# Batch 0 of a two-layer conditional kernel: B21 for both row tiles ahead of B22, and another order of the first loads

**Trace summary.** One profiled execution on the slowest core, in us unless ns is written; L12 is line 12 of the kernel. 1 busy time (PEld: TensorE's weight loads), 2 busy tenths in 40 slices (PEclk: granted clock), 3 DMA queues, 4 the chain that ended last, 5 costly groups with the idle time before them and its releaser, 6 DMA issues.

```text
span 402.3 us, 7424 instructions
## 1 busy us (share of the span) xinstructions
PE 397.4 (99%) x2734; PEld 374.9 (93%) x2734; DVE 292.1 (73%) x737; ACT 180.8 (45%) x381; POOL 7.5 (2%) x17
## 2 busy tenths in 40 slices
PE   8999999999999999999999999999999999999997
PEld 4999999999988999889998999989998899988996
DVE  3989975899957875678756786578865887658733
ACT  4768524756325362344614355153631445334420
POOL 0041000000000000000000000000000000000000
PEclk9999999999999999999999999999999999999999
DMA  7997005743067230873218630384305743075002
GB/s 238 399 381 268 28 0 158 245 122 107 0 198 231 97 105 2 253 215 88 73 37 280 202 109 5 91 274 158 107 0 156 243 127 106 2 220 146 2 0 106
DMA packets 32004, 56.10 MB, mean 139 GB/s; under 512 B 3680, under 2 KB 8672, under 8 KB 31968
## 3 DMA queue, kind: packets, MB, share of 16 engines
q1 hardware_dynamic: 31392, 54.58, 42.3%
q10 hardware_dynamic: 576, 1.05, 0.9%
HBM read 47.22 MB, written 8.39 MB: 138 GB/s over the span
## 4 chain that ended last, share of the span: by engine, by line
PE 96%; DVE 1%; DMA 1%; SPq 0%; issue 0%; ACT 0%
PE ps L948 39%; PE ps L874 22%; PE ps L876 15%; PE ps L906 6%; PE ps L886 6%; PE ps L871 4%; PE ps L872 4%; DMA a_raw<-w_adapt 1%; PE ps L858 1%; PE ps L893 0%; SPq L256 0%; DVE b_hl L554 0%; DVE out_sb L715 0%; ACT e L442 0%; DVE out_sb L703 0%
## 5 line engine op out<-in xcount | busy, mean ns | idle before, releaser
L874 PE MATMUL ps<-x_hl,a_hl 128*128 128x512 f32 x384 | 133.7, 394 | 0.0
L876 PE MATMUL ps<-x_hl,a_hl 128*128 128x256 f32 x464 | 129.1, 278 | 0.0
L554 DVE TENSOR_TENSOR a_hl<-a_raw,a_hl 128x512 fp32r<-128x512 f32 x116 | 77.7, 687 | 25.0 <-ACT a_hl L389 25.0
L948 PE MATMUL ps<-w_hl,s_hl 128*128 128x290 f32 x672 | 93.5, 297 | 0.0
L948 PEld LDWEIGHTS ps<-w_hl,s_hl 128*128 128x128 f32 x672 | 91.2, 189 | 0.0
L874 PEld LDWEIGHTS ps<-x_hl,a_hl 128*128 128x128 f32 x384 | 72.0, 188 | 17.0 <-issue 0.3
L876 PEld LDWEIGHTS ps<-x_hl,a_hl 128*128 128x128 f32 x464 | 87.5, 188 | 0.0
L389 ACT CAST a_hl<-a_raw 128x512 fp32r<-128x512 f32 x116 | 69.2, 621 | 22.7 <-DMA a_raw<-w_adapt 21.9
L948 PE MATMUL ps<-w_hl,y_hl 128*128 128x290 f32 x504 | 70.7, 298 | 0.0
L948 PEld LDWEIGHTS ps<-w_hl,y_hl 128*128 128x128 f32 x504 | 68.3, 189 | 0.3
L438 ACT COPY out_sb<-ps 128x290 f32<-128x290 f32 x56 | 22.6, 403 | 47.4 <-PE ps L948 47.0
(11 more groups left out here) (74 smaller groups left out, 378.2 us busy)
## 6 DMA issues: line engine op xcount, KB each, us to landing
a_raw<-w_adapt SPq DMA_DIRECT2D x117, 256.0 KB, 3.5
x_raw<-xT SPq DMA_DIRECT2D x28, 256.0 KB, 4.0
out<-out_sb SPq DMA_DIRECT2D x14, 384.0 KB, 4.1
early_raw<-w_adapt SPq DMA_DIRECT2D x10, 256.0 KB, 5.8
w_raw<-w_res SPq DMA_DIRECT2D x8, 290.0 KB, 6.6
out<-out_sb SPq DMA_DIRECT2D x16, 128.0 KB, 3.6
w_raw<-w_res SPq DMA_DIRECT2D x8, 162.0 KB, 6.4
x_raw<-xT ACTq DMA_DIRECT2D x4, 256.0 KB, 4.2
```

Source lines behind the costliest of these rows:

```text
L554: return nc.vector.tensor_tensor(to, raw, high.bitcast(F32), ALU.subtract)
L874: nc.tensor.matmul(bank, a_h, x_hl[:, k, :, :].rearrange("p h n -> p (h n)"), start=(k == 0), stop=False)
L876: last = nc.tensor.matmul(bank[:, 0:TOK], a_l, x_hl[:, k, 0, :], start=False, stop=(k == K - 1))
L948: last = nc.tensor.matmul(ps[:, bank + run, 0:Q], y[:, yl, k, :], w_hl[op][:, k, h, run * Q:(run + 1) * Q], start=(start and k == 0 and i ...
```

**Old kernel.**

- time, median of 3: 405.48 us
- profiled execution: time / span in the trace: 404.06 us / 402.3 us
- granted TensorE clock: 1.0 of full speed throughout
- PE (matmul) busy: 397.4 us, 99%
- DVE busy: 292.1 us, 73%
- ACT busy: 180.8 us, 45%
- batch 0: first real matmul / stage 2 begins / batch 1 begins: 7.61 / 31.40 / about 61.5 us
- busy between 25 and 50 us: PE, DVE: 25.00 us, 24.79 us

**Computes.**

```python
# x (8, 256, 1024); weight (16, 1024, 1024); W (1024, 1024); A (8, 16, 1024); Bm (8, 1024, 16)
y = x + einsum('bij,bkj->bik', x, weight[ids1])

logits = einsum('btd,ed->bte', y, Wr) + 5.0 * one_hot(ids0)
topw, topi = top_k(logits, 2)
gates = scatter(softmax(topw), topi)
h = einsum('btd,erd->bter', y, A)
out = y + einsum('btd,od->bto', y, W) + 2.0 * einsum('bter,bte,eor->bto', h, gates, Bm)
```

**Patch.** At the start, x's fourth piece goes from ScalarE's queue to SyncE's, behind half rows 0 and 1. Half row 2 is loaded, cast and subtracted in two pieces, and its pieces are subtracted ahead of x's fourth. In stage 2 of batch 0 the second half of the sum over k no longer takes B21 and B22 together for row tile 0: CC and CB (B21) are finished first, then CD, then CX (B22). The two turns and the four groups of `lora` move accordingly, and the pieces are evacuated in another order. VectorE subtracts B22's splits later and on a semaphore of their own, and two of its three splits of batch 1's x move behind the first gates. The number of matmuls stays.

```diff
-PIECES = [(0, 1, 2, 3, 6, 7, 4, 5)] + [range(8)] * (NB - 2) + [(0, 1, 4, 5, 6, 7, 3, 2)]
+PIECES = [(0, 1, 6, 7, 4, 5, 2, 3)] + [range(8)] * (NB - 2) + [(0, 1, 4, 5, 6, 7, 3, 2)]
...
-            for m in range(1, 2 * OT):
+            load_a(0, a_id, 1)
+            load_first_x(sp, XP - 1)
+            for i in range(2):
+                at = slice(i * HK // 2, (i + 1) * HK // 2)
+                sp.dma_start(a_raw[:, 2, 1, at], w_adapt[a_id, 1, :, at]).then_inc(third_in[i], 16)
+            for m in range(3, 2 * OT):
...
+            def high_third(i):
+                act.wait_ge(third_in[i], 16)
+                at = slice(i * HK // 2, (i + 1) * HK // 2)
+                nc.scalar.copy(a_hl[:, 2, 0, at], a_raw[:, 2, 1, at]).then_inc(third_high, 1)
...
-                for m in range(RING):
+                for m in range(RING - 1):
                     high_a(1, m)
                 for k in range(KC):
                     high_t(T3, k)
+                high_a(1, RING - 1)
                 weight_of_second(0, 0)
                 high_hgT(0, 0)
                 weight_of_second(0, 1)
-                for piece in range(2):
-                    plain_result(0, piece)
                 high_hgT(0, 1)
-                for piece in PIECES[0][2:]:
+                for piece in PIECES[0]:
...
-            for i in range(XP):
+            for i in range(XP - 1):
                 load_first_x(act, i)
             for i in range(XP):
                 high_x(0, i)
-            for m in range(ASIS, RING + 3):
+            for i in range(2):
+                high_third(i)
+            for m in range(ASIS + 1, RING + 3):
...
+            def low_b22(k):
+                dve.wait_ge(w_high, splits(k + KC))
+                dve.wait_ge(t_sum[T2 - T1], k + 1)
+                dve.wait_ge(t_sum[T3 - T1], k + 1)
+                low(w_hl[B22][:, k, 1, :], w_raw[B22][:, k, 1, :], w_hl[B22][:, k, 0, :]).then_inc(b22_split, 1)
...
                 sum_t4(0)
+                sum_t2(2)
                 low_w(KC)
                 sum_t4(1)
-                sum_t2(2)
+                sum_t2(3)
                 low_w(KC + 1)
                 sum_t4(2)
-                sum_t2(3)
+                low_b22(0)
                 low_w(KC + 2)
                 sum_t4(3)
+                low_b22(1)
                 low_w(KC + 3)
-                for i in range(XP - 1):
-                    low_x(1, i)
+                low_b22(2)
+                low_b22(3)
+                low_x(1, 0)
                 gates(0, 0)
                 low_b()
                 low_hgT(0, 0)
                 gates(0, 1)
+                low_x(1, 1)
+                low_hgT(0, 1)
                 low_a(1, 0)
-                low_hgT(0, 1)
                 low_a(1, 1)
-                low_x(1, XP - 1)
+                low_x(1, 2)
+                low_x(1, 3)
                 for m in range(2, RING):
...
-            for i in range(XP):
+            for i in range(XP - 1):
                 low_x(0, i)
-            for m in range(ASIS, RING + 2):
+            for i in range(2):
+                low_third(i)
+            low_x(0, XP - 1)
+            for m in range(ASIS + 1, RING + 2):
...
+                        if b == 0 and m == ASIS:
+                            if k % 2 == 0:
+                                pe.wait_ge(third_split, k // 2 + 1)
+                        elif k % KC == 0:
+                            pe.wait_ge(a_split, b * 2 * OT + m - ASIS)
...
-                    if k > KC + 1:
-                        plain(k - 2, y_hl[:, A22], (CB,), (0,), False, False)
-                    if k == K - 1:
-                        plain(k - 1, y_hl[:, A22], (CB,), (0,), False, False)
                     pe.wait_ge(y_split, k + 1)
-                    pe.wait_ge(w_split, splits(k))
-                    last = plain(k, y_hl[:, A12], (CC, CX), (0, 1), False, k == K - 1)
-                last.then_inc(h_done, 1)
-                plain(K - 1, y_hl[:, A22], (CB,), (0,), False, True).then_inc(h_done, 1)
+                    pe.wait_ge(w_split, k + 1)
+                    for t, (bank, y) in enumerate(((CC, A12), (CB, A22))):
+                        last = plain(k, y_hl[:, y], (bank,), (0,), False, k == K - 1)
+                        if k == K - 1:
+                            last.then_inc(h_done, 1)
                 for k in range(KC, K):
+                    pe.wait_ge(b22_split, k - KC + 1)
                     plain(k, y_hl[:, A22], (CD,), (1,), False, k == K - 1)
                     if k == KC + 1:
                         turn(0, 0)
+                for k in range(KC, K):
+                    plain(k, y_hl[:, A12], (CX,), (1,), False, k == K - 1)
+                    if k == KC + 1:
+                        turn(0, 1)
                     elif k == K - 2:
-                        lora(0, 0, range(4))
-                        turn(0, 1)
-                lora(0, 1, PIECES[0][4:])
+                        lora(0, 0, (0, 1))
+                lora(0, 1, (6, 7, 4, 5))
+                lora(0, 0, (2, 3))
```

More of the change, by code:

```diff
@@ L133, in build @@
         first_in = [sem(f"first_in{i}") for i in range(2)]
+        third_in = [sem(f"third_in{i}") for i in range(2)]
+        third_high = sem("third_high")
+        third_split = sem("third_split")
         early_in = [sem(f"early_in{i}") for i in range(2 * OT - RING)]
@@ L142, in build @@
         w_split = sem("w_split")
+        b22_split = sem("b22_split")
         b12_high = sem("b12_high")
@@ L209, in h_bank, with row_tile_by @@
             return banks(b)[4 * t]
+        def row_tile_by(b, t):
+            return max(PIECES[b].index(4 * t + i) for i in range(4)) + 1
         def result(b, piece):
@@ L300, in store @@
                 if part == 0:
-                    wait_evac(sp, b, 4 * t + 4)
+                    wait_evac(sp, b, row_tile_by(b, t))
                     sp.dma_start(out[b, rows, TURN:D], out_sb[:, t, AR:AR + D - TURN]).then_inc(stored[t], 16)
@@ L387, in high_a @@
                     g = ring(b, m)
-                    act.wait_ge(a_in[g % RING], 16 * (g // RING + (0 if g % RING == 0 else 1)))
+                    act.wait_ge(a_in[g % RING], 16 * (g // RING + (0 if g % RING in (0, 2) else 1)))
                 nc.scalar.copy(half_row(b, m, a_hl, early_hl)[:, 0, :],
                                half_row(b, m, a_raw, early_raw)[:, 1, :]).then_inc(a_high, 1)
+            def high_third(i):
+                act.wait_ge(third_in[i], 16)
+                at = slice(i * HK // 2, (i + 1) * HK // 2)
+                nc.scalar.copy(a_hl[:, 2, 0, at], a_raw[:, 2, 1, at]).then_inc(third_high, 1)
             def high_y(b, o):
@@ L561, in low_a, with low_third @@
             def low_a(b, m):
-                dve.wait_ge(a_high, b * 2 * OT + m + 1 - ASIS)
+                dve.wait_ge(a_high, b * 2 * OT + m - ASIS)
                 hl = half_row(b, m, a_hl, early_hl)
                 low(hl[:, 1, :], half_row(b, m, a_raw, early_raw)[:, 1, :], hl[:, 0, :]).then_inc(a_split, 1)
+            def low_third(i):
+                dve.wait_ge(third_high, i + 1)
+                at = slice(i * HK // 2, (i + 1) * HK // 2)
+                low(a_hl[:, 2, 1, at], a_raw[:, 2, 1, at], a_hl[:, 2, 0, at]).then_inc(third_split, 1)
             def sum_y(b, o):
@@ L586, in low_w @@
             def low_w(k):
[L587 to L597, removed]
+                if k < KC:
+                    op = B11
+                    dve.wait_ge(w_high, splits(k))
+                    dve.wait_ge(t_sum[T1 - T1], k + 1)
+                else:
+                    op = B21
+                    dve.wait_ge(w_high, splits(k) - 1)
+                    dve.wait_ge(t_sum[T4 - T1], k - KC + 1)
+                low(w_hl[op][:, k % KC, 1, :], w_raw[op][:, k % KC, 1, :],
+                    w_hl[op][:, k % KC, 0, :]).then_inc(w_split, 1)
+            def low_b22(k):
[3 more added lines that the diff above has]
+                low(w_hl[B22][:, k, 1, :], w_raw[B22][:, k, 1, :], w_hl[B22][:, k, 0, :]).then_inc(b22_split, 1)
             def low_b12(k):
@@ L862, in stage1 @@
                             continue
-                        if k % KC == 0:
-                            pe.wait_ge(a_split, b * 2 * OT + m + 1 - ASIS)
+                        if b == 0 and m == ASIS:
[3 more added lines that the diff above has]
+                            pe.wait_ge(a_split, b * 2 * OT + m - ASIS)
                         if o == (1 if b == 0 else 0) and k % (K // XP) == 0:
```

**Effect.** The edit hardly moved the run time (-0.27%).

The kernel after took 404.03 us (median of five, 403.50 to 404.59) beside 405.48 us for the kernel before (404.02 to 405.49): a ratio of 0.9973, with a 95% interval of 0.996 to 0.9986. The ratio is taken over all runs and means 1.1 us less, with 0.6 to 1.6 us inside the interval; the two medians alone are 1.45 us apart. Timed a second time, the same kernel took 404.97 us beside 404.40 us, ratio 1.0009 (0.9995 to 1.0023). The gain of the first timing did not come back. Of the 1.45 us between its medians, 1.05 us lies in the kernel before: its median was 405.48 us there and 404.43 and 404.40 us in two later timings, 58 runs in all.

The account below looks back on a forecast made before the run. TensorE was taken to bound the kernel, its batch 0 waits being what can be saved: 0.45 + 0.4 - 0.25 = 0.6 us less, all kept to the end, giving 404.9 us, in the range 404.2 to 405.5 us.

Parts of the forecast that it names:

- kept to the end: After batch 0 TensorE runs without a gap until the tail, so all of the 0.6 us saved stays in the time.
- The first wait: Start of batch 0: TensorE's 0.5 us wait for the first half row goes almost wholly, about 0.45 us.
- x's fourth piece should be there when wanted: First output tile: x's fourth piece, first wanted six k steps later, should be there by then; no size given.
- splitting half row 2: Start of batch 0: loading half row 2 in two pieces keeps its splits ahead of TensorE; no size given.
- The two waits at the gates: Stage 2 of batch 0: waits of 0.2 us before a turn and before a product with b_lora go, 0.4 us.
- The new wait: Before stage 2's first turn: TensorE waits about 0.25 us for VectorE, free at about 50.1 us; covers the second turn.
- B21's last split: Stage 2 of batch 0: this split is ready about 0.7 us before it is used.

**Why the prediction was right in direction in the first timing, and partly wrong in its steps.**

The forecast was 0.6 us less (404.9 us, range 404.2 to 405.5 us) from three terms: 0.45 us from TensorE's wait for the first load, 0.4 us from its two waits for VectorE around the gates, 0.25 us lost to a new one there. The first timing gave a ratio of 0.9973, 1.1 us less. Its direction agrees, and the forecast's size (ratio 0.9985) lies at the edge of its interval (0.996 to 0.9986); its median of 404.03 us is 0.17 us below the range. The second timing of the same kernel gave 1.0009, and its interval (0.9995 to 1.0023) does not hold the forecast. So the agreement of the first timing was in good part luck.

**The main cause.** The change nearly cancels itself in batch 0. The new order of stage 2 shortens that stage by 0.95 us (30.14 to 29.19 us in the trace when it is the only change), as the gates' and turns' time is now covered by 48 matmuls on B22. The new order of the first loads brings TensorE to stage 2 0.4 to 0.9 us earlier, and then makes that stage about 1.4 us longer (31.52 us instead of 30.14 us with the loads changed alone; 30.61 and 30.76 us instead of 29.19 us in the whole change), because W, the shared dense weight, lands 2 us later. VectorE's first sum with W begins at 24.59 us instead of 23.26 us, and VectorE, busy almost without a gap from then on, gives the splits of B11 and B21 and the gates late. In the first profile of the change TensorE's stops for these three are 0.60, 0.14 and 0.56 us by the starts of its matmuls, 1.30 us together. With both parts, batch 1 starts at 61.48 and 61.35 us in two profiles, against 61.38 and 61.72 us before: on average 0.13 us less. That is what the traces of the change itself show. The rest of the measured 1.1 us has no place in them. The kernel before, compared with itself, came out at 1.0017, and its median was 405.48 us in the first timing and 404.4 us in two later ones. The first gain was most likely helped by that; no profile of a shorter execution of that timing was taken, so this part is argued and not shown.

**The gain "kept to the end".** The forecast let TensorE run without a gap after batch 0. In single executions that does not hold: from the start of batch 1 to the end of the span the kernel before took 340.9 us in its first profile and 342.2 us in its second, and the two profiles of the change 341.3 and 342.2 us. Most of this is stage 1 of batch 1, 23.03 us in one execution and 24.60 us in another of the unchanged kernel, by when loads land. A batch after that takes 48.05 us, and now and then 0.2 to 0.6 us more, with no wait of a matmul listed. With stage 2's new order alone the profile starts batch 1 1.08 us before the first profile of the kernel before and yet ends 0.2 us after it. So the length of a stage can be compared between these traces, and the whole span cannot.

**The first wait (0.45 us).** The mechanism held: with the fourth piece of x moved off ScalarE's queue, the first real matmul began at 6.28 to 6.79 us in three profiles, and at 7.33 to 8.31 us in the five where it was not moved. That is more than foreseen, partly because the matmuls on zeros ended earlier, at 6.1 to 7.0 us in the three profiles; they ended at 7.11 and 6.35 us in two of the unchanged kernel, so this varies without the change. But most of it was lost within one output tile: in the first profile of the change TensorE started 1.13 us earlier and began its second tile only 0.38 us earlier. The forecast said that x's fourth piece should be there when wanted and that splitting half row 2 (a 256 KB load of the adapter's weight) keeps its splits ahead of TensorE. Both were wrong in that execution. The piece was usable only at 9.16 us (7.27 us before), the weight loads stopped 0.35 us for it, and its cast stands ahead of half row 2's on ScalarE, so that the second tile began 0.45 us late by the starts of the matmuls (0.28 us as listed).

**The two waits at the gates (0.4 us).** They went, but the term was mis-sized: by the starts of the matmuls around them they cost 0.66 us, 0.32 and 0.34 us, and the stage became 0.95 us shorter. The list of waits gave each 0.2 us. A matmul's listed duration (0.30 us) is longer than its pace (0.135 us), so up to 0.16 us of every stop is hidden behind it. The Trainium skill (Perfetto Trace Analysis, "Tensor Engine Instruction (MATMUL, LD_WEIGHTS)") says that the end time of these instructions is estimated and not observed; the 0.15 us listed for a stop of 0.32 us agrees.

**The new wait (0.25 us).** It stands where it was forecast, before the first turn (the transpose of the gated `h`), and covers the second turn as forecast. It is 0.40 us as listed, and 0.56 us by the starts, because VectorE reached the gates at 51.14 us instead of 50.1 us. The step that failed is the assumption that VectorE's work is tied to the clock of the kernel before. It is tied to W's arrival. The forecast looked at the moved x piece only for TensorE's first tile, and not at what stands behind it on SyncE's queue: W's first load was issued 1.0 us later and was usable 2.1 us later.

**B21's last split, forecast to be ready 0.7 us before it is used.** It was not. In the first profile of the change VectorE worked on it from 48.52 us to about 49.27 us:

```profile
48.52 0.75 DVE L574 TENSOR_TENSOR w_hl<-w_raw,w_hl 128x580 fp32r<-128x580 f32 x1
```

The weight load of B21's last k then starts at 49.39 us, 0.30 us after the one before it instead of 0.135 us. That stop of about 0.15 us stands in no list of waits, being shorter than what a matmul's listed duration hides. TensorE also waited for B11's fourth split, 0.43 us as listed, which the forecast did not name. With stage 2's new order alone and two loads put ahead of W, so that W came 3.4 us later, the same wait for B11 (0.60 us) and the same stop at the first turn (0.44 us) came back and stage 2 took 30.83 us instead of 29.19 us. That shows W's arrival to be enough for both.

**What to carry to other kernels.**

Moving a load forward moves everything behind it on that queue: follow the queue to the operand whose consumer has no slack, here W, whose arrival starts an engine that is then busy almost without a gap for 25 us. Splitting one load into two adds an issue to all that follow: SyncE's issues stand about 0.5 us apart here, and with half row 2 split alone W's first load was issued at 13.18 us instead of 12.11 us (0.2 us of that because SyncE's first load was later). When two parts of a change act on one stage, take each alone, and compare a kernel with itself first: here that comparison moved by 0.17%, more than the parts' sum, while the length of one stage in the traces repeated within 0.15 us. Size a stop of TensorE by the starts of its matmuls and not by the listed wait.

**What the runs showed of the hardware.**

- One half row in batch 1 was cast at 69.26 us in one execution and at 71.43 us in another of the same kernel, with the load issued at 64.58 and 64.92 us; in seven of eight profiles of all kernels TensorE then waited for splits of half rows in that stage. The stage took 23.0 us without and up to 24.7 us with such waits.
- With x's fourth piece and the two pieces of half row 2 on SyncE's queue, the DMA engines moved 225 GB/s between 7 and 9 us in one execution and 302 GB/s in another of the same kernel, against 343 GB/s before; between 9 and 11 us it was 287 and 277 GB/s against 385 GB/s. With the fourth piece back on ScalarE's queue it was 346 GB/s and then 314 GB/s. SyncE issued W's first load about 1 us later in both cases. How much of W's delay comes from the later issue and how much from the emptier engines was not separated.
- Matmuls of 290 columns started 0.135 us apart and were listed with 0.30 us each. A stop of 0.32 us was listed with 0.15 us, and one of about 0.15 us not at all.
